# A decoder layer on one core: two VectorE copies of attention results moved ahead of other work, and TensorE's output projection moved ahead of one pair's products

## The chip, the cores and the metric

The kernel runs on one core of one Trainium2 chip. The metric is the device time of one execution in microseconds (us). Each kernel is run several times; medians and ranges are given. One further execution was taken by the hardware profiler, and all rows below come from it. A difference of about 0.5% or more can be told from no change here.

## The reference, cut to what matters

The input x is 8 sequences of 256 rows of 256 numbers. One decoder layer is computed in float32:

```python
# self-attention: 16 heads of 16, causal, window of 64
qkv = x @ W_qkv
scores = einsum(q, k) * SCALE + window_mask        # allowed: j <= i and j > i - 64
out = softmax(scores) @ v
x = layernorm(x + out @ W_out)
# cross-attention over 77 context rows, one head of 256
x = layernorm(x + softmax((x @ Wq + bq) @ (ctx @ Wk + bk).T / 16) @ (ctx @ Wv + bv))
# mixture of experts: 32 experts of 256 -> 128 -> 256, the best 4 of a sigmoid gate for each row
gates = sigmoid(x @ expert_sel.T); sel_val, sel_idx = top_k(gates, 4)
x = layernorm(x + sum over the 4 of gate * relu(x @ keys[e]) @ values[e])
```

## The kernel before, in words

All five engines run programs written by hand; each is strictly in the order of its code, and semaphores tie them together.

**Two phases.** The first treats one sequence per *round*. Round b holds the self-attention of sequence b (`att`), the projections of sequence b + 1 (`front`), the output projection, first norm and cross-attention of sequence b - 1 (`tail`, t1), and the second norm, the gates and the routing of sequence b - 2 (`late`, t2). Rounds 0 to 2 are written out, rounds 3 to 6 are the loop on each engine, rounds 7 to 9 are written out and have no `front`. GpSimd scatters the routed rows of sequence b - 3 to DRAM (`scatter`, L533), eight indirect DMAs a round. The second phase reads the routed rows back by expert, multiplies them, scatters the products and makes the last norm. The change touches nothing in it but one wait.

**Self-attention of a round.** The 256 queries are four blocks of 64 (`qb`), the heads two halves, so there are 8 groups g = 2 qb + r, of 4 head pairs each. A group passes through all engines:

- TensorE `score(b, qb)`: the mask (L671) and the products (L680) of groups 2 qb and 2 qb + 1 into two of three PSUM banks `bank_s`.
- VectorE `soft_max(b, g)`: the negated maximum (L1198).
- ScalarE `exps(b, g)`: the exponentials with their sums (L993).
- VectorE `invert(b, g)`: the reciprocals `rs` (L1205).
- GpSimd `scale(b, g)`: the probabilities times `rs` in SBUF (L523).
- TensorE `turn_probs(b, g)`: transposes into `bank_t` (L690); ScalarE copies them to SBUF (L1002).
- TensorE `attend(b, g)`: the products with the values into `bank_o` (L707). Groups 2 qb and 2 qb + 1 fill the two halves of the one bank.
- VectorE `gather(b, qb)`: the copy of `bank_o` into `att_t` (L1212).

There is only one `bank_o`, so `attend` of an even group waits for the `gather` of the pair before it:

```python
if r == 0:
    w(pe, att_done, b * NQ + qb)
```

and `gather` of a sequence's first pair also waits for the output projection of the sequence before it, which reads `att_t`:

```python
dve.wait_ge(pv_done, b * NG + 2 * qb + 2)
if qb == 0:
    w(dve, done["op"], b)
```

**What else stands around the change.** TensorE: `tail_op` (L656 with wo_sb) is the output projection of sequence b - 1; `late_x2t` (L639) transposes x2; `tail_cs` (L752, L757) makes the cross-attention scores. VectorE: `best_gates` (L1312 to L1316) turns gate logits to gates and takes the best; `cross_max` (L1263) takes the maxima of `tail_cs`; `best_experts` (L1327 to L1338) takes the indices; `copies` (L1299 to L1306) writes each row four times with its gate and its number into `xs`, SBUF to SBUF, for GpSimd's scatter, and waits until the scatters of all earlier sequences have landed; `rows` (L1347 to L1357) makes the places in DRAM; `cross_residual` (L1269, L1272 and the statistics) and `layer_norm2` follow in the next round.

Of the kernel before, what the change touches and what calls it, by code (L numbers as in the profile page):

```python
# [19 lines left out]
def decoder_layer(nc, x, ctx_in, w_qkv, w_out, wq, bq, wk, bk, wv, bv, expert_sel, keys, values, out, rows_dram, parts_dram):  # L20
    B, S, D = x.shape
# [3 lines left out]
    DC = D // P  # L25
# [26 lines left out]
    with ExitStack() as stack:  # L52
# [6 lines left out]
        def sem(name):  # L59
            return stack.enter_context(nc.semaphore(name))  # L60
# [106 lines left out]
        experts_in = sem("experts_in")  # L167
# [164 lines left out]
        def keys_of(qb):  # L332
            return (0, WIN) if qb == 0 else (WIN * (qb - 1), P)
# [247 lines left out]
        def _(pe):  # L581
# [102 lines left out]
            def turn_probs(b, g):  # L684
                kw = keys_of(g // 2)[1]
                n = b * NG + g
                pe.wait_ge(scaled, n + 1)
                w(pe, pt_done, n)
                for a in range(GP):
                    last = pe.transpose(bank_t[0:kw, a * P:a * P + P], pb[BANK_AT[g]][:, a * kw:a * kw + kw], ident[:])  # L690
                last.then_inc(t_done, 1)
# [44 lines left out]
            def tail_op(t1):  # L736

                pe.wait_ge(att_done, t1 * NQ + NQ)
                project_rows("op", t1 + 1, att_t, lambda k: wo_sb[:, k, :])
# [64 lines left out]
            def round_(b, att, front, tail, late):  # L804
                t1, t2 = b - 1, b - 2
                first, second = [isinstance(b, int) and b == i for i in range(2)]
                if att:
                    score(b, 1)
                    turn_probs(b, 0)
                if front:  # L810
                    front_xt(b + 1)
                if tail:
                    attend(t1, 7)
                if tail and not att:
                    pe.wait_ge(exp_done, B * NG)
                    keep_warm(1)

                if att:
                    turn_probs(b, 1)
                if front:  # L820
                    front_q(b + 1)
                if att:
                    attend(b, 0)

                if att:
                    score(b, 2)
                    turn_probs(b, 2)
                    attend(b, 1)
                if first:
                    make_context(0)  # L830
                    make_context(1)
                if tail:
                    tail_op(t1)
                if late:
                    late_x2t(t2)

                if att:
                    attend(b, 2)
                    turn_probs(b, 3)
                if first:  # L840
                    for i in range(2, 5):
                        make_context(i)
                if second:
                    make_context(SETUP)
                if late:
                    late_lg(t2)
                if late and not att:
                    keep_warm(1 if tail else 2)

                if att:  # L850
                    score(b, 3)
                    turn_probs(b, 4)
                    attend(b, 3)
                if first:
                    for i in range(5, 7):
                        make_context(i)
                if second:
                    make_context(SETUP + 1)
                if tail:
                    tail_x1t(t1)  # L860

                if front:
                    front_k(b + 1)
                if att:
                    turn_probs(b, 5)
                    attend(b, 4)
                if first:
                    for i in range(7, SETUP):
                        make_context(i)
                if second:  # L870
                    make_context(SETUP + 2)
                if tail:
                    tail_cs(t1)
                if tail and not att:
                    keep_warm(1)

                if att:
                    turn_probs(b, 6)
                    attend(b, 5)
                if front:  # L880
                    score(b + 1, 0)
                if tail:
                    tail_p2t(t1)
                if late:
                    late_rk(t2)
                if second:
                    make_context(SETUP + 3)

                if front:
                    if first:  # L890
                        pe.wait_ge(ctx_added, SETUP)
                    if second:
                        pe.wait_ge(ctx_added, PIECES)
                    front_v(b + 1)
                if att:
                    turn_probs(b, 7)
                    attend(b, 6)
                if tail:
                    tail_co(t1)
                if tail and not att:  # L900
                    keep_warm(3)
# [30 lines left out]
            pe.transpose(bank_s[1][0:1, 0:NTILES], tile_col[0:NTILES, 1:2], ident[0:NTILES, 0:NTILES]).then_inc(turned, 1)  # L932
            pe.wait_ge(tables, 2)
            keep_warm(10)
            pe.wait_ge(experts_in, 16 * 12)

            bank_x, bank_h, bank_y = bank_s, [bank_t, bank_m[0]], bank_m[1:]

# [212 lines left out]
        def _(dve):  # L1151
# [40 lines left out]
            def soft_max(b, g):  # L1192

                kw = keys_of(g // 2)[1]
                n = b * NG + g
                u = BANK_AT[g]
                dve.wait_ge(s_ready, n + 1)
                dve.tensor_reduce(mx[u][:], bank_s[u][:, 0:GP * kw].rearrange("p (a j) -> p a j", a=GP), AX.X, ALU.max,  # L1198
                                  negate=True).then_inc(mx_done, 1)
# [176 lines left out]
            def round_(b, att, front, tail, late):  # L1376
                t1, t2 = b - 1, b - 2
                first, second = [isinstance(b, int) and b == i for i in range(2)]

                if att:  # L1380
                    invert(b, 1)
                if tail and not att:
                    gather(t1, 3)
                if late:
                    cross_residual(t2)
                if att:
                    soft_max(b, 2)

                if tail and att:
                    gather(t1, 3)  # L1390
                if att:
                    keep_v(b)
                    invert(b, 2)
                    soft_max(b, 3)
                if late:
                    layer_norm2(t2)

                if att:
                    invert(b, 3)
                    soft_max(b, 4)  # L1400
                if first:
                    add_bias(0)
                    add_bias(1)

                if att:
                    gather(b, 0)
                    invert(b, 4)
                if tail:
                    out_residual(t1)
                if att:  # L1410
                    soft_max(b, 5)
                if first:
                    for i in range(2, 5):
                        add_bias(i)
                if second:
                    add_bias(SETUP)
                if tail:
                    layer_norm1(t1)

                if att:  # L1420
                    invert(b, 5)
                    soft_max(b, 6)
                if late:
                    best_gates(t2)
                if first:
                    for i in range(5, 7):
                        add_bias(i)
                if second:
                    add_bias(SETUP + 1)

                if att:
                    gather(b, 1)
                    invert(b, 6)
                    soft_max(b, 7)
                if front:
                    keep_k(b + 1)
                if first:
                    for i in range(7, SETUP):
                        add_bias(i)
                    bias_scores()  # L1440
                if second:
                    add_bias(SETUP + 2)
                if tail:
                    cross_max(t1)
                if late:
                    best_experts(t2)

                if att:
                    invert(b, 7)
                if front:  # L1450
                    soft_max(b + 1, 0)
                if late and not (att and not front):
                    copies(t2)
                if second:
                    add_bias(SETUP + 3)

                if att:
                    gather(b, 2)
                if front:
                    soft_max(b + 1, 1)  # L1460
                    invert(b + 1, 0)
                if late and att and not front:
                    copies(t2)
                if late:
                    rows(t2)

# [157 lines left out]
```

## Time and profile before

| | |
|---|---|
| time, median of 3 runs | 458.88 us (458.83 to 460.86) |
| profiled execution, its own time | 458.13 us |
| its span (first to last instruction) | 455.6 us |
| mean granted TensorE clock, share of full speed | 0.927 |
| busy share of the span: TensorE products / VectorE / ScalarE / GpSimd | 80% / 65% / 52% / 50% |

The span is the profiler's; the time of the same execution is 2.5 us more, which lies around it. The loop's rounds 3 to 6 lie between about 110 and 217 us of the span, round 7 up to about 243 us, rounds 8 and 9 and the tables up to about 290 us, and the second phase fills the rest. The busy shares are averages over stretches that are bounded by different engines.

### The profile page before, as it was taken

How to read it: one execution, taken by the hardware profiler on the slowest of the kernel's cores; microseconds unless marked ns; L12 is line 12 of the kernel's file. 1: busy time of each engine (PE TensorE's matmuls, PEld its weight loads, DVE VectorE, ACT ScalarE, POOL GpSimd, SP SyncE). 2: the span in 40 equal slices, each digit the busy share in tenths (PEclk: the TensorE clock that was granted, in tenths of full speed). 3: DMA queues.
4: the chain of work that ended last, by engine and by line, in shares of the span. 5: the costliest groups of instructions: out<-in, count | busy, mean ns of one | idle time of the engine just before them, and what ended most of it. 6: DMA issues, size and time to landing. Idle time of an engine off the chain costs nothing.

```text
span 455.6 us, 11338 instructions
## 1 busy us (share of the span) xinstructions
PE 366.2 (80%) x3341; PEld 283.9 (62%) x3341; DVE 297.3 (65%) x842; ACT 235.9 (52%) x908; POOL 227.3 (50%) x256
## 2 busy tenths in 40 slices
PE   5799999999999999999877777999998899880000
PEld 3666766787777877777654342698887778770000
DVE  3344553578786887878678653487777777770496
ACT  2264656586877768687682112265555455430036
POOL 7222221133746647375665356077777777776000
PEclk9999999999999999999899958999999999996555
DMA  7411615125462553536261122646665655620994
GB/s 175 119 48 25 177 40 158 36 50 153 139 182 93 146 158 97 157 109 183 80 209 59 46 82 81 178 144 186 192 180 183 189 175 178 194 71 0 375 405 141
DMA packets 60840, 63.71 MB, mean 140 GB/s; under 512 B 16425, under 2 KB 53638, under 8 KB 60811
## 3 DMA queue, kind: packets, MB, share of 16 engines
q1 hardware_dynamic: 53131, 46.48, 35.9%
q0 software_dynamic: 7680, 16.87, 10.3%
q8 instruction: 15, 0.25, 0.2%
q14 instruction: 14, 0.11, 0.1%
HBM read 35.94 MB, written 27.36 MB: 139 GB/s over the span
## 4 chain that ended last, share of the span: by engine, by line
PE 43%; DVE 18%; issue 14%; DMA 10%; POOL 7%; ACT 4%; SPq 2%; POOLq 1%; DVEq 0%; ACTq 0%
PE bank_m L647 6%; POOL parts L571 5%; PE bank_t L690 5%; PE bank_s L680 5%; PE bank_o L707 4%; PE bank_m L656 3%; PE bank_m L968 3%; DMA parts<-qx,xs 2%; PE bank_m L639 2%; ACT pb L993 2%; DVE xs L1306 2%; PE bank_s L948 2%; PE bank_m L959 2%; POOL rows L533 2%; PE bank_s L671 2%
## 5 line engine op out<-in xcount | busy, mean ns | idle before, releaser
L523 POOL TENSOR_TENSOR pb<-pb,rs 128x512 f32<-128x512 f32 (+1 forms) x64 | 59.7, 932 | 117.3 <-DVE rs L1205 117.1
L993 ACT ACTIVATE pb<-bank_s,mx 128x128 f32<-128x128 f32 (+1 forms) x256 | 87.0, 354 | 16.2 <-DVE mx L1198 15.4
L533 POOL DMA_INDIRECT rows<-xs,slot x56 | 55.6, 992 | 23.9 <-issue 14.0
L1002 ACT ACTIVATE pt<-bank_t 128x512 f32<-128x512 f32 (+1 forms) x64 | 38.4, 599 | 43.3 <-PE bank_t L690 43.1
L571 POOL DMA_INDIRECT parts<-qx,xs x48 | 47.3, 985 | 14.6 <-issue 13.4
L993 ACT ACTIVATION_READ_ACCUMULATOR pb<-bank_s,mx 128x1 f32 x256 | 52.7, 206 | 0.0
L690 PE MATMUL bank_t<-ident,pb 128*128 128x128 f32 (+1 forms) x256 | 41.0, 284 | 3.4 <-POOL pb L523 1.9
L1113 ACT ACTIVATE xt<-keys_sb 128x256 f32 x48 | 19.6, 409 | 46.4 <-PE bank_t L959 31.9
L1198 DVE TENSOR_REDUCE mx<-bank_s 128x4 f32<-128x512 f32 (+1 forms) x64 | 38.7, 606 | 3.6 <-PE bank_s L680 3.6
L680 PE MATMUL bank_s<-kt,qx 64*128 64x128 f32 (+1 forms) x512 | 36.0, 280 | 0.6 <-DMA qx<-qt 0.6
L680 PEld LDWEIGHTS bank_s<-kt,qx 64*128 64x128 f32 x512 | 35.3, 196 | 1.4 <-DMA qx<-qt 0.8
L647 PE MATMUL bank_m<-xt,wqkv_sb 128*128 128x256 f32 x128 | 34.5, 417 | 1.8 <-ACT xt L1006 1.0
L707 PE MATMUL bank_o<-pt,vw 128*32 128x64 f32 (+1 forms) x1024 | 27.6, 225 | 8.6 <-DVE att_t L1212 6.6
L690 PEld LDWEIGHTS bank_t<-ident,pb 128*128 128x128 f32 (+1 forms) x256 | 27.6, 135 | 11.0 <-issue 3.3
L1113 ACT ACTIVATE qt<-keys_sb 128x256 f32 x48 | 19.6, 408 | 26.8 <-PE bank_m L959 26.8
L571 POOL DMA_INDIRECT parts<-qx,xg x24 | 23.7, 986 | 18.9 <-DVE qx L1534 12.1
L707 PEld LDWEIGHTS bank_o<-pt,vw 128*32 128x32 f32 (+1 forms) x1024 | 17.7, 109 | 22.4 <-issue 16.9
L647 PEld LDWEIGHTS bank_m<-xt,wqkv_sb 128*128 128x128 f32 x128 | 25.3, 207 | 7.4 <-issue 3.3
L1534 DVE SCALAR_TENSOR_TENSOR qx<-bank_m,xs 128x256 f32<-128x256 f32 x48 | 21.0, 479 | 11.0 <-PE bank_m L968 9.3
L1205 DVE RECIPROCAL rs<-rsum 128x4 f32<-128x4 f32 x64 | 11.1, 174 | 25.6 <-ACT pb L993 23.5
L571 POOL DMA_INDIRECT parts<-qx,wqkv_sb x24 | 23.6, 984 | 7.3 <-issue 6.4
L716 PE MATMUL bank_s<-k2t,ident 128*128 128x512 f32 x44 | 26.0, 734 | 0.6 <-DVE exp_tab L1509 0.6
(207 smaller groups left out, 805.4 us busy)
## 6 DMA issues: line engine op xcount, KB each, us to landing
xs<-rows SPq DMA_DIRECT2D x48, 129.0 KB, 2.3
rows<-pad_rows SPq DMA_DIRECT2D x8, 516.0 KB, 7.0
keys_sb<-in_L_ffn_keys SPq DMA_DIRECT2D x16, 256.0 KB
values_sb<-in_L_ffn_values SPq DMA_DIRECT2D x8, 512.0 KB
keys_sb<-parts SPq DMA_DIRECT2D x8, 512.0 KB, 6.7
values_sb<-parts SPq DMA_DIRECT2D x8, 512.0 KB, 12.7
xg<-rows SPq DMA_DIRECT2D x24, 129.0 KB
wqkv_sb<-rows SPq DMA_DIRECT2D x24, 129.0 KB
```

Of the source, the lines that this page charges most:

```text
L523: pool.tensor_tensor(out=p3, in0=p3, in1=rs[u][:].unsqueeze(2).broadcast_to([P, GP, kw]), op=ALU.mult)\
L533: pool.indirect_dma_start(rows_dram, bass.IndirectOffsetOnAxis(ap=slot_of(b)[:, n:n + 1], axis=0), xs_of(b)[:, t, k, :], None).then_inc(sc ...
L571: pool.indirect_dma_start(parts_dram, bass.IndirectOffsetOnAxis(ap=xg[k][:, j, D:D + 1].bitcast(U32), axis=0), yb[k % RING][:, j, :], None ...
L647: last = pe.matmul(job_bank[job][:, c * S:c * S + S], weights(k, c), src[:, k, :], start=(k == 0), stop=(k == DC - 1))
L680: last = pe.matmul(banks[r][:, at:at + kw], qx[f, c * NQ + qb, 2 * a:2 * a + 2, :].rearrange("p h q -> p (h q)"), kt[f, c, k0:k0 + kw], st ...
L690: last = pe.transpose(bank_t[0:kw, a * P:a * P + P], pb[BANK_AT[g]][:, a * kw:a * kw + kw], ident[:])
L707: last = pe.matmul(bank_o[a * VC:a * VC + VC, r * WIN:r * WIN + WIN], vw[0:kw, window, a // 2 * GP + 2 * r + a % 2, h, :], pt[g % 2][0:kw, ...
L716: pe.matmul(bank_s[1][:], ident[:], k2t[:, 0, 0:512], start=True, stop=True)
L993: ins = act.activation(pb[u][:, f], bank_s[u][:, f], ACT.Exp, bias=mx[u][:, a:a + 1], accum_out=rsum[u][:, a:a + 1])
L1002: act.activation(pt[g % 2][0:kw, :], bank_t[0:kw, :], ACT.Copy).then_inc(pt_done, 1)
L1113: act.activation(expert_keys[k % 2][:, j, :], keys_sb[:, bass.ds(e, 1), :, :].rearrange("p a c f -> p (a c f)"), ACT.Copy)
L1198: dve.tensor_reduce(mx[u][:], bank_s[u][:, 0:GP * kw].rearrange("p (a j) -> p a j", a=GP), AX.X, ALU.max, negate=True).then_inc(mx_done, 1)
```

## The change

Three orders change, and one wait's number.

1. VectorE: `gather(b, 1)` is issued right behind `soft_max(b, 6)`, ahead of `best_gates`; before, it stood behind it.
2. VectorE: `gather(b, 2)` is issued ahead of `copies`; before, it stood behind it in the rounds with `front` (in round 7 it was ahead already).
3. TensorE: `tail_op` is issued ahead of `attend(b, 1)`; before, it stood behind it.
4. TensorE's wait ahead of the second phase is for all 24 loads of expert weights and not for 12.

```diff
                 if att:
                     score(b, 2)
                     turn_probs(b, 2)
+                if tail:
+                    tail_op(t1)
+                if att:
                     attend(b, 1)
                 if first:
                     make_context(0)
                     make_context(1)
-                if tail:
-                    tail_op(t1)
                 if late:
                     late_x2t(t2)
...
-            pe.wait_ge(experts_in, 16 * 12)
+            pe.wait_ge(experts_in, 16 * B * (DC + 1))
...
                 if att:
                     invert(b, 5)
                     soft_max(b, 6)
+                    gather(b, 1)
                 if late:
                     best_gates(t2)
...
                 if att:
-                    gather(b, 1)
                     invert(b, 6)
                     soft_max(b, 7)
...
                 if front:
                     soft_max(b + 1, 0)
-                if late and not (att and not front):
+                if att:
+                    gather(b, 2)
+                if late:
                     copies(t2)
...
-                if att:
-                    gather(b, 2)
                 if front:
                     soft_max(b + 1, 1)
                     invert(b + 1, 0)
-                if late and att and not front:
-                    copies(t2)
                 if late:
                     rows(t2)
```

VectorE's instructions of the loop around `best_gates`, before (att_t<-bank_o is `gather`, ex, gates and top_v are `best_gates`):

```order
L1198 TENSOR_REDUCE mx<-bank_s 128x4
L1312 TENSOR_SCALAR ex<-ex 128x64
L323 ISA
L1313 RECIPROCAL gates<-ex 128x64
L323 REGISTER_ALU
L1316 MAX top_v<-gates 128x8 x2
L323 REGISTER_ALU
L1212 COPY att_t<-bank_o 128x2x64
L1205 RECIPROCAL rs<-rsum 128x4
```

And the same place in the changed kernel, whose lines below the diff have numbers one higher:

```order
L1199 TENSOR_REDUCE mx<-bank_s 128x4
L1213 COPY att_t<-bank_o 128x2x64
L1313 TENSOR_SCALAR ex<-ex 128x64
L323 ISA
L1314 RECIPROCAL gates<-ex 128x64
L323 REGISTER_ALU
L1317 MAX top_v<-gates 128x8 x2
L323 REGISTER_ALU
L1206 RECIPROCAL rs<-rsum 128x4
```

The copy went from behind the two MAX to ahead of the first gate instruction. VectorE's instructions of the loop around `copies`, before (all xs and row_id instructions are `copies`):

```order
L1205 RECIPROCAL rs<-rsum 128x4
L1197 REGISTER_ALU
L1198 TENSOR_REDUCE mx<-bank_s 128x4
L287 REGISTER_ALU
L1299 TENSOR_SCALAR xs<-top_v 128x8
L1301 COPY xs<-row_id 128x8
L1302 ISA
L1303 TENSOR_SCALAR row_id<-row_id 128x8
L1306 COPY xs<-x 128x4x256 x2
L1212 COPY att_t<-bank_o 128x2x64
L1197 REGISTER_ALU
L1198 TENSOR_REDUCE mx<-bank_s 128x4
```

And in the changed kernel:

```order
L1206 RECIPROCAL rs<-rsum 128x4
L1198 REGISTER_ALU
L1199 TENSOR_REDUCE mx<-bank_s 128x4
L1213 COPY att_t<-bank_o 128x2x64
L287 REGISTER_ALU
L1300 TENSOR_SCALAR xs<-top_v 128x8
L1302 COPY xs<-row_id 128x8
L1303 ISA
L1304 TENSOR_SCALAR row_id<-row_id 128x8
L1307 COPY xs<-x 128x4x256 x2
L1198 REGISTER_ALU
L1199 TENSOR_REDUCE mx<-bank_s 128x4
```

The copy went from behind the five xs and row_id instructions to ahead of them. TensorE's instructions of the loop around the output projection, before (L656 is `tail_op`, L707 `attend`, L639 `late_x2t`):

```order
L690 MATMUL bank_t<-ident,pb 128x128 x4
L707 MATMUL bank_o<-pt,vw 32x64 x8
L738 ISA
L656 MATMUL bank_m<-wo_sb,att_t 128x256 x4
L780 ISA
L639 MATMUL bank_m<-ident,x 128x128 x4
L287 REGISTER_ALU
L707 MATMUL bank_o<-pt,vw 32x64 x8
```

And in the changed kernel:

```order
L690 MATMUL bank_t<-ident,pb 128x128 x4
L738 ISA
L656 MATMUL bank_m<-wo_sb,att_t 128x256 x4
L707 MATMUL bank_o<-pt,vw 32x64 x8
L780 ISA
L639 MATMUL bank_m<-ident,x 128x128 x4
L287 REGISTER_ALU
L707 MATMUL bank_o<-pt,vw 32x64 x8
```

The four products of `tail_op` and the eight of `attend(b, 1)` changed places; what is ahead of them and behind them is the same.

## Rows read from the trace of the kernel before

**Rows 1.** Waits, 102 to 209 us: waiting engine and line, releaser, total, times, longest.
```profile
PE bank_o L707 <- DVE att_t L1212: 4.1, 11, 0.4
```

**Rows 2.** Timeline of TensorE in one loop round: start, us, line, operation, [idle before].
```profile
144.30 0.43 PE L707 MATMUL bank_o<-pt,vw 64*32 64x64 f32 x16
144.66 1.99 PE L656 MATMUL bank_m<-wo_sb,att_t 128*128 128x256 f32 x8
146.49 0.60 PE L639 MATMUL bank_m<-ident,x 128*128 128x128 f32 x4
147.37 0.43 PE L707 MATMUL bank_o<-pt,vw 128*32 128x64 f32 x16 [0.29 <-DVE att_t L1212]
...
154.70 0.43 PE L707 MATMUL bank_o<-pt,vw 128*32 128x64 f32 x16 [0.42 <-DVE att_t L1212]
...
155.52 1.01 PE L757 MATMUL bank_m<-ctx_room,x1t 128*128 x8
156.50 0.63 PE L690 MATMUL bank_t<-ident,pb 128*128 128x128 f32 x4
...
157.54 1.00 PE L680 MATMUL bank_s<-kt,qx 64*128 64x64 f32 x16
...
161.72 0.43 PE L707 MATMUL bank_o<-pt,vw 128*32 128x64 f32 x16 [0.43 <-DVE att_t L1212]
```

**Rows 3.** Timeline of VectorE in the same round.
```profile
139.96 0.66 DVE L1198 TENSOR_REDUCE mx<-bank_s 128x4 f32<-128x512 f32 x1
...
146.79 0.29 DVE L1212 COPY att_t<-bank_o 128x128 f32<-128x128 f32 x1 [1.21 <-issue]
147.26 0.18 DVE L1205 RECIPROCAL rs<-rsum 128x4 f32<-128x4 f32 x1 [0.18 <-ACT pb L993]
...
152.24 0.65 DVE L1312 TENSOR_SCALAR ex<-ex 128x64 f32<-128x64 f32 x1
...
156.57 0.32 DVE L1263 TENSOR_REDUCE cneg<-bank_m 128x2 f32<-128x154 f32 x1 [1.00 <-PE bank_m L757]
...
158.43 0.17 DVE L1205 RECIPROCAL rs<-rsum 128x4 f32<-128x4 f32 x1
158.59 0.42 DVE L1198 TENSOR_REDUCE mx<-bank_s 128x4 f32<-128x256 f32 x1
158.94 0.81 DVE L1299 TENSOR_SCALAR xs<-top_v 128x8 f32<-128x8 f32 x1
...
161.14 0.28 DVE L1212 COPY att_t<-bank_o 128x128 f32<-128x128 f32 x1
...
166.70 0.66 DVE L1198 TENSOR_REDUCE mx<-bank_s 128x4 f32<-128x512 f32 x1
```

**Rows 4.** Timeline of GpSimd in the same round.
```profile
151.80 1.03 POOL L523 TENSOR_TENSOR pb<-pb,rs 128x512 f32<-128x512 f32 x1 [0.98 <-DVE rs L1205]
...
154.31 0.97 POOL L533 DMA_INDIRECT rows<-xs,slot  x1 [0.30 <-issue]
155.31 1.05 POOL L523 TENSOR_TENSOR pb<-pb,rs 128x512 f32<-128x512 f32 x1
158.68 1.04 POOL L523 TENSOR_TENSOR pb<-pb,rs 128x512 f32<-128x512 f32 x1 [2.33 <-DVE rs L1205]
```

**Rows 5.** Timeline of TensorE in round 2, which has no scatters.
```profile
102.00 1.01 PE L757 MATMUL bank_m<-ctx_room,x1t 128*128 128x77 f32 x8
102.84 0.60 PE L690 MATMUL bank_t<-ident,pb 128*128 128x128 f32 x4
```

**Rows 6.** Timeline of VectorE: the first instruction of `copies` in rounds 2 and 7.
```profile
106.29 0.17 DVE L1299 TENSOR_SCALAR xs<-top_v 128x8 f32<-128x8 f32 x1
...
239.20 0.41 DVE L1299 TENSOR_SCALAR xs<-top_v 128x8 f32<-128x8 f32 x1 [0.56 <-DMA rows<-xs,slot]
```

**Rows 7.** Windows: stretch, us, busy of PE, PEld, DVE, ACT, POOL, then PEclk, DMA share, GB/s.
```profile
217.00:222.00 5.00, 2.95 (x60) 2.07 (x58) 3.87 (x16) 2.75 (x12) 2.59 (x3) 1.00 0.17 59
222.00:225.20 3.20, 3.20 (x26) 2.56 (x28) 2.99 (x9) 1.82 (x9) 2.64 (x3) 0.50 0.46 119
```

## The prediction, made before the changed kernel was run

> **What bounds the kernel now.** I read the waits first, over the loop's rounds: TensorE waits for the gathers 4.1 us in 11 places [rows 1]. That is what the two moved copies address, so the question is whether those waits lie on the path that sets the length of a round. I then read the timelines of TensorE, VectorE and GpSimd in one loop round side by side. A round takes 26.74 us, from `soft_max(b, 2)` at 139.96 to the same one at 166.70 [rows 3].
>
> TensorE waits before `attend(b, 2)` (0.29 us), `attend(b, 4)` (0.42) and `attend(b, 6)` (0.43) [rows 2]. Where nothing waits, an instruction starts a little ahead of the modelled end of the one before it (the products at 144.30 end at 144.73, the next start at 144.66), so the last two waits take about 0.5 us each.
>
> But another wait hides behind the second. `tail_cs` ends at 155.52 + 1.01 = 156.53 and `turn_probs(b, 6)` starts at 156.50, 0.03 us ahead of that end [rows 2]. In round 2, where nothing is late, the same pair overlaps by 103.01 - 102.84 = 0.17 us [rows 5]. So 0.14 us of waiting lies there, although no view lists it. It is for GpSimd: `scale(b, 6)` ends at 155.31 + 1.05 = 156.36 [rows 4], and 0.14 us from GpSimd's end to TensorE's start gives 156.50. In front of `scale(b, 6)` GpSimd is busy without a gap worth the name from `scale(b, 5)` at 151.80 on, with two scatters between [rows 4]. Upstream of that the chain runs over exponentials, maxima and reciprocals back to `soft_max(b, 2)`: VectorE's reciprocals wait for ScalarE, as `invert(b, 4)` does, 0.18 us [rows 3]. None of it passes through a gather.
>
> Downstream, `turn_probs(b, 6)` leads to `score(b + 1, 0)`, which ends at 158.54 [rows 2], then VectorE has `soft_max(b + 1, 0)` at 158.59, and works through `copies`, `gather(b, 2)`, `rows` and `cross_residual` to `soft_max(b + 1, 2)` at 166.70 [rows 3], where the circle closes. **The circle** is thus 139.96 to 156.50 (16.54 us, mostly ScalarE, VectorE, GpSimd), 2.09 us of TensorE, and 8.11 us of VectorE. What shortens a round has to shorten one of these.
>
> **The first moved copy, `gather(b, 1)`.** The copy occupies VectorE about 0.2 us. Moved ahead of L1312 it should cost nothing: L1312 takes 0.65 us, from 152.24 to 152.89, and `scale(b, 5)` on GpSimd ends at 152.83 [rows 3, 4]. The same thing is seen on L1299: 0.81 us, from 158.94 to 159.75, while `scale(b, 7)` runs until 159.72 [rows 3, 4], against 0.17 us in round 2 with GpSimd idle [rows 6]. So VectorE's instructions that read and write SBUF stand still until GpSimd's multiplication is over, while the maximum from PSUM at 158.59, which overlaps the same `scale(b, 7)`, does not. The gather reads PSUM and fits into such a stall.
>
> The Trainium skill (SBUF — State Buffer, section "SBUF: two separate sides") has the rule: a GpSimd instruction and a VectorE instruction in a two-port mode or with two SBUF inputs exclude each other for a whole instruction. By that rule the gather in the stall would be free, by a rule of plain issue order it would cost its 0.2 us, and the trace agrees with the first by the stalls that end with GpSimd's.
>
> TensorE's wait before `attend(b, 4)` then goes, and `tail_cs` ends 0.49 us earlier, at 156.04. `turn_probs(b, 6)` does not follow: it stays at 156.50 behind `scale(b, 6)`, and the 0.49 us become a wait there. But `cross_max`, idle 1.00 us for `tail_cs` until 156.57 [rows 3], goes to 156.08, and with it `best_experts` and `invert(b, 7)`, from 158.43 to 157.94. So `scale(b, 7)` runs from 158.19 to 159.23 instead of 158.68 to 159.72.
>
> **The second moved copy, `gather(b, 2)`.** `soft_max(b + 1, 0)` stays at 158.59 (it needs the score). Before, L1299 starts at 158.94 and stalls to 159.75; after, the gather goes in at 158.94, L1299 at 159.14, and it stalls only to about 159.27, as `scale(b, 7)` ends at 159.23. If the GpSimd end had not moved, L1299 would end at 159.75 as before. So two terms on the circle: the gather no longer adds its time, 161.34 - 161.14 = **0.20 us**, because it lies in the stall, and the stall is shorter by 0.49 less a little for the gather's own start, about **0.40 us** (bounds: 0 if `invert(b, 7)` does not move, 0.48 if all of it comes through). 0.60 us a round together. TensorE follows: its 0.5 us at `attend(b, 6)` are gained and needed, since by its own work it would reach `attend(b + 1, 0)` about 0.7 us earlier and VectorE's circle allows 0.6. `copies` waits for the landing of the scatters; the last one is issued at 154.31 [rows 4] and copies start at 158.94 without a wait, so some tenths earlier should still do; only round 7 shows a wait for it, 0.56 us [rows 6].
>
> **`tail_op` ahead of `attend(b, 1)`.** Before, `gather(b, 0)` waits for `tail_op` (144.66 + 1.99 = 146.65, gather at 146.79) [rows 2, 3]. After, it waits for `attend(b, 1)`, which now ends last: the projection takes 146.49 - 144.66 = 1.83 us of the array from 144.30, the pair's products start at 146.13 and end 0.43 later at 146.56. A gain of 0.09 us, which ends at `invert(b, 4)`: that waits for ScalarE at 147.26 anyway, and the gather is over at 147.08. So 0 on the circle (bounds: +0.1 to -0.1 us a round). In round 1, where no transposes cover it, perhaps 0.1 us once.
>
> **The wait for 24 loads.** The last loads are issued in round 7 and the wait stands ahead of the second phase, tens of microseconds later: 0.
>
> **Sum.** The stretch from `turn_probs(b, 6)` to the next `soft_max(b + 1, 2)` with both terms occurs after rounds 3, 4, 5 and 6: 4 x 0.60 = 2.4 us. (Round 2 has no scatters and L1299 does not stall there, 0.17 us [rows 6], so the gather costs its time ahead of `copies` instead of behind: 0.) In round 7 `gather(b, 2)` was ahead already, but `gather(b, 1)` moves `invert(b, 7)` and GpSimd ahead, and L1299's 0.41 us at 239.20 [rows 6] should become 0.17: 0.24. With 0.1 from round 1: 2.7 us. Against its own time the profiled execution goes from 458.13 to 455.4 and its span from 455.6 to 452.9; the median was 458.88, 0.75 above the profiled execution, so I forecast 458.88 - 2.7 = **456.2 us**.
>
> **Rivals.**
> - *TensorE bounds the round, and all its gather waits come back.* For it: TensorE is busy almost all the round. Against: the missing overlap at `turn_probs(b, 6)`. It would give 0.49 + 0.50 + 0.09 = 1.1 us in each of 4 rounds and some 0.7 in round 7: 5.1 us, 453.8. Chance 0.12.
> - *The wait only changes its place.* The wait at `turn_probs(b, 6)` takes the first 0.5 us, and `invert(b, 7)` or something between does not come earlier, so only 0.20 us a round remains, or the 0.20 goes too since the gather finds no stall. 4 x 0.20 + 0.3 = 1.1 us, 457.8; with nothing at all 458.9. Chance 0.28.
> - *Slower: the clock.* In 222.0 to 225.2 the granted clock was 0.50 of full speed, the 1.2 GHz level, after five us in which TensorE was busy for 2.95 at full clock [rows 7]. 26 products took all of 3.20 us there; about 1.4 us of it would not have been taken at 2.4 GHz, an estimate from half of the busy time. The change gathers TensorE's idle time at one place in the round, before `turn_probs(b, 6)` (0.14 + 0.49 us). If the clock fell there in each loop round, 4 x 1.4 - 2.7 = 2.9 us more: 461.8. It decides from two such falls on (2.8 against 2.7). Against it: TensorE does the same work in a shorter round, so its idle share falls. Chance 0.07. The Trainium skill (TensorE: Matmul & The Clock Gate, Part 1) describes the same two levels and ties the lower one to low activity.
> - My forecast: 0.53.
>
> **How the numbers follow.** The forecast's own spread is 4 x (0.4 to 0.7) + 0.1 to 0.5, so 1.7 to 3.3 us, 455.6 to 457.2. The range takes in both rivals on the faster and the neutral side: 453.6 to 458.9. About 0.5%, 2.3 us, is what can be told from no change, so "faster" needs 456.6 or less: the first rival and some four fifths of the forecast, 0.55; "same" 0.38; "slower" 0.07.
>
> **What the trace after would show.** `attend(b, 4)` and `attend(b, 6)` without a wait; idle time of about 0.6 us before `turn_probs(b, 6)`, put down to `scale(b, 6)`; `invert(b, 7)` finished before `soft_max(b + 1, 0)` can start, which then waits for the score; L1299 (now L1300) at 0.1 to 0.3 us instead of 0.81; loop rounds of 26.1 us; `gather(b, 0)` still waited for by `attend(b, 2)`. Wrong would be a stall of L1300 still near 0.6 us, a wait of `copies` for the scatters in the loop, rounds under 25.8 us, or a clock under full speed within the loop.

## The result

The changed kernel takes **454.14 us** (median of 4 runs, 453.42 to 454.78) against 458.86 (4 runs, 457.17 to 460.86): a ratio of 0.9895, interval 0.9852 to 0.9938. Forecast was 456.2, range 453.6 to 458.9. Two later comparisons gave 455.96 against 458.29 (0.9949, 0.9918 to 0.9981) and 454.46 against 458.31 (0.9897, 0.9866 to 0.9928). So the gain is 2.3 to 4.7 us by medians; the three profiled spans are 451.9, 453.8 and 452.7, on average 2.8 below the 455.6 of before.

The head of the profile after (busy us, share of the span, instructions):

```profile
span 451.9 us, 11338 instructions
PE 364.5 (81%) x3341; PEld 283.5 (63%) x3341; DVE 293.1 (65%) x842; ACT 235.2 (52%) x908; POOL 227.3 (50%) x256
```

TensorE's timeline after, in the same loop round as [rows 2], and `turn_probs(b, 6)` in rounds 3 and 6 at its two ends (line numbers of VectorE's code are one higher than before):

```profile
128.66 0.63 PE L690 MATMUL bank_t<-ident,pb 128*128 128x128 f32 x4 [0.52 <-POOL pb L523]
...
142.50 1.89 PE L656 MATMUL bank_m<-wo_sb,att_t 128*128 128x256 f32 x8
144.33 0.43 PE L707 MATMUL bank_o<-pt,vw 64*32 64x64 f32 x16
...
152.51 0.43 PE L707 MATMUL bank_o<-pt,vw 128*32 128x64 f32 x16
...
153.26 1.01 PE L757 MATMUL bank_m<-ctx_room,x1t 128*128 x8
154.80 0.63 PE L690 MATMUL bank_t<-ident,pb 128*128 128x128 f32 x4 [0.52 <-POOL pb L523]
...
159.52 0.43 PE L707 MATMUL bank_o<-pt,vw 128*32 128x64 f32 x16
...
206.98 0.63 PE L690 MATMUL bank_t<-ident,pb 128*128 128x128 f32 x4 [0.52 <-POOL pb L523]
```

`attend(b, 4)` and `attend(b, 6)` (152.51, 159.52) wait for nothing, and a wait of 0.52 us for `scale(b, 6)` stands before `turn_probs(b, 6)`. Three rounds take 206.98 - 128.66 = 78.32 us, 26.11 each; before, 209.97 - 129.70 = 80.27, 26.76 each, from these two rows of its timeline:

```profile
129.70 0.63 PE L690 MATMUL bank_t<-ident,pb 128*128 128x128 f32 x4
...
209.97 0.63 PE L690 MATMUL bank_t<-ident,pb 128*128 128x128 f32 x4
```

TensorE's waits say the same in sums (100 to 206 us: total, times, longest), beside the 4.1 us of [rows 1]:

```profile
PE bank_t L690 <- POOL pb L523: 1.6, 3, 0.5
PE bank_o L707 <- DVE att_t L1213: 0.5, 2, 0.3
```

VectorE's timeline after, against [rows 3]:

```profile
138.26 0.66 DVE L1199 TENSOR_REDUCE mx<-bank_s 128x4 f32<-128x512 f32 x1
...
144.97 0.29 DVE L1213 COPY att_t<-bank_o 128x128 f32<-128x128 f32 x1 [1.09 <-PE bank_o L707]
145.56 0.18 DVE L1206 RECIPROCAL rs<-rsum 128x4 f32<-128x4 f32 x1 [0.30 <-ACT pb L994]
...
150.54 0.28 DVE L1213 COPY att_t<-bank_o 128x128 f32<-128x128 f32 x1
150.73 0.45 DVE L1313 TENSOR_SCALAR ex<-ex 128x64 f32<-128x64 f32 x1
...
154.31 0.32 DVE L1264 TENSOR_REDUCE cneg<-bank_m 128x2 f32<-128x154 f32 x1 [0.37 <-PE bank_m L757]
...
156.18 0.17 DVE L1206 RECIPROCAL rs<-rsum 128x4 f32<-128x4 f32 x1
156.89 0.42 DVE L1199 TENSOR_REDUCE mx<-bank_s 128x4 f32<-128x256 f32 x1 [0.54 <-PE bank_s L680]
157.23 0.28 DVE L1213 COPY att_t<-bank_o 128x128 f32<-128x128 f32 x1
157.43 0.17 DVE L1300 TENSOR_SCALAR xs<-top_v 128x8 f32<-128x8 f32 x1
...
164.36 0.66 DVE L1199 TENSOR_REDUCE mx<-bank_s 128x4 f32<-128x512 f32 x1
```

GpSimd's timeline after, against [rows 4]:

```profile
150.10 1.03 POOL L523 TENSOR_TENSOR pb<-pb,rs 128x512 f32<-128x512 f32 x1 [0.97 <-DVE rs L1206]
...
152.61 0.97 POOL L533 DMA_INDIRECT rows<-xs,slot  x1 [0.30 <-issue]
153.60 1.05 POOL L523 TENSOR_TENSOR pb<-pb,rs 128x512 f32<-128x512 f32 x1
156.43 1.04 POOL L523 TENSOR_TENSOR pb<-pb,rs 128x512 f32<-128x512 f32 x1 [1.78 <-DVE rs L1206]
```

Count each event from its own `soft_max(b, 2)` (139.96 before, 138.26 after):

| event | before | after |
|---|---|---|
| `turn_probs(b, 6)` starts | 16.54 | 16.54 |
| `cross_max` starts | 16.61 | 16.05 |
| `invert(b, 7)` starts | 18.47 | 17.92 |
| `soft_max(b + 1, 0)` starts | 18.63 | 18.63 |
| first instruction of `copies` ends | 19.79 | 19.34 |
| next `soft_max(b + 1, 2)` starts | 26.74 | 26.10 |

The first four rows go the way that was forecast: `turn_probs(b, 6)` and `soft_max(b + 1, 0)` do not move by a hundredth, the branch over `tail_cs` comes 0.55 us earlier, where 0.49 was forecast. The stall ends 0.45 us earlier with `gather(b, 2)` inside it, and the 0.20 us of the copy are gone from behind: 0.65.

Where the whole 3.7 us of span went, from marks in both traces: 0.67 in the first 47 us (below), 0.23 in round 1, 0.01 up to `soft_max(2, 2)`, 0.35 in round 2, 2.39 in the loop (`soft_max(3, 2)` to `soft_max(7, 2)`, 106.51 us before and 104.12 after), 0.26 from there to the tables of the second phase, and -0.21 after them. In the repeats the loop takes 103.92 and 103.93.

### The profile page after: what moved, and what is told of

Same layout as the page of the kernel before. It is cut to its first block, busy times and chain, and to the rows that moved or that the text cites. A ratio compares the mean times of both kernels' runs of the same rounds, so it can differ in the third digit from the quotient of the medians.

```text
span 451.9 us, 11338 instructions
## 1 busy us (share of the span) xinstructions
PE 364.5 (81%) x3341; PEld 283.5 (63%) x3341; DVE 293.1 (65%) x842; ACT 235.2 (52%) x908; POOL 227.3 (50%) x256
## 4 chain that ended last, share of the span: by engine, by line
PE 32%; issue 20%; POOL 18%; DVE 13%; DMA 10%; ACT 2%; SPq 2%; POOLq 1%; DVEq 0%; ACTq 0%
POOL rows L533 7%; POOL pb L523 6%; POOL parts L571 4%; PE bank_t L690 4%; PE bank_s L680 3%; PE bank_m L647 3%; PE bank_m L969 3%; DMA parts<-qx,wqkv_sb 2%; PE bank_o L707 2%; PE bank_s L949 2%; PE bank_m L656 2%; DMA parts<-qx,xs 2%; PE bank_m L960 2%; DMA wqkv_sb<-rows 2%; PE bank_m L639 1%
## 5 line engine op out<-in xcount | busy, mean ns | idle before, releaser
L647 PE MATMUL bank_m<-xt,wqkv_sb 128*128 128x256 f32 x128 | 32.7, 401 | 1.6 <-ACT xt L1007 0.8
L707 PE MATMUL bank_o<-pt,vw 128*32 128x64 f32 (+1 forms) x1024 | 28.1, 227 | 3.6 <-DVE att_t L1213 1.8
L707 PEld LDWEIGHTS bank_o<-pt,vw 128*32 128x32 f32 (+1 forms) x1024 | 17.7, 110 | 18.0 <-issue 14.2
L647 PEld LDWEIGHTS bank_m<-xt,wqkv_sb 128*128 128x128 f32 x128 | 24.2, 199 | 6.9 <-issue 3.3
L1516 DVE COPY x1t<-bank_s 128x512 f32<-128x512 f32 x24 | 16.5, 687 | 16.1 <-PE bank_s L949 15.9
```

The source lines that it names most:

```text
L647: last = pe.matmul(job_bank[job][:, c * S:c * S + S], weights(k, c), src[:, k, :], start=(k == 0), stop=(k == DC - 1))
L707: last = pe.matmul(bank_o[a * VC:a * VC + VC, r * WIN:r * WIN + WIN], vw[0:kw, window, a // 2 * GP + 2 * r + a % 2, h, :], pt[g % 2][0:kw, ...
```

## Experiments

Kernels that ran beside one another share their runs of the kernel before. "Round" is the distance of `turn_probs(b, 6)` between rounds 3 and 6, divided by three: 26.76 before, and 26.11, 26.12 and 26.12 in the three profiles of the changed kernel. It repeats to about 0.01 us, where medians move by a microsecond or two, so it is what I judge by.

### One part at a time

Four kernels of one comparison (kernel before: 458.29). The first moves only `gather(b, 1)`; it and the next two also wait for the 24 loads.

```diff
                     soft_max(b, 6)
+                    gather(b, 1)
...
-                    gather(b, 1)
                     invert(b, 6)
```

> Only gather(b, 1) is moved ahead of best_gates (and the wait for 24 loads is in). Circle theory (GpSimd's stall of VectorE and the chain through scale(b, 6) set the round): invert(b, 7) comes 0.5 us earlier, so L1299's stall of 0.81 us shrinks to about 0.35, and a loop round takes about 26.3 us, 4 x 0.45 = 1.8 us less in all; turn_probs(b, 6) shows a wait of about 0.5 us for scale(b, 6). Rival (TensorE bounds the round): 0.49 us a round too, but with no wait before turn_probs(b, 6), and L1299's stall without part in it. Rival (the wait only changes its place): 26.7 us a round, no gain.

Round 26.21, 456.15 us, ratio 0.9939 (0.9912 to 0.9967): 0.55 us a round, and 1.97 in the loop. The wait before `turn_probs(b, 6)` is there (0.52 us for `scale(b, 6)`), and L1299 takes 0.27 us, not 0.81. VectorE's timeline of this kernel:

```profile
158.19 0.42 DVE L1198 TENSOR_REDUCE mx<-bank_s 128x4 f32<-128x256 f32 x1 [0.54 <-PE bank_s L680]
158.53 0.27 DVE L1299 TENSOR_SCALAR xs<-top_v 128x8 f32<-128x8 f32 x1
```

The second moves only `gather(b, 2)`:

```diff
-                if late and not (att and not front):
+                if att:
+                    gather(b, 2)
+                if late:
                     copies(t2)
...
-                if att:
-                    gather(b, 2)
...
-                if late and att and not front:
-                    copies(t2)
```

> Only gather(b, 2) is moved ahead of copies. Circle theory: the gather lies in L1299's stall, whose end stays with scale(b, 7), so a round gets 0.20 us shorter, 0.8 us in all, although TensorE's wait of 0.43 us before attend(b, 6) is gone altogether; L1299 takes about 0.6 us. Rival (TensorE bounds the round): 0.5 us a round, 2.0 in all.

Round 26.57, 457.89 us, ratio 0.9977 (0.9952 to 1.0003): 0.19 us a round, the length of the copy and not of TensorE's wait. VectorE's timeline:

```profile
158.82 0.42 DVE L1198 TENSOR_REDUCE mx<-bank_s 128x4 f32<-128x256 f32 x1
159.16 0.28 DVE L1212 COPY att_t<-bank_o 128x128 f32<-128x128 f32 x1
159.36 0.63 DVE L1299 TENSOR_SCALAR xs<-top_v 128x8 f32<-128x8 f32 x1
```

The copy goes into the stall and L1299 loses that much of its own: 0.63 instead of 0.81 us. Before `attend(b, 4)` TensorE still waits 0.42 us.

The third moves only `tail_op`:

```diff
+                if tail:
+                    tail_op(t1)
+                if att:
                     attend(b, 1)
...
-                if tail:
-                    tail_op(t1)
```

> Only tail_op is moved ahead of attend(b, 1). Circle theory: a loop round stays at 26.7 us, since gather(b, 0) still ends before invert(b, 4) can start; in round 1, where nothing lies between, 0.1 to 0.25 us once. Rival (the earlier gather(b, 0) helps TensorE, which bounds): 0.1 us a round or more, 0.5 us in all.

Round 26.76, 458.04 us, ratio 0.9986 (0.9959 to 1.0012): nothing in the loop. By the round the parts give 0.55 + 0.19 + 0 = 0.74 us, and all of them together 0.65. The difference is the cover: with `gather(b, 1)` moved, only 0.27 - 0.17 = 0.10 us of stall is left in L1299, so of the 0.20 us of the second copy 0.10 are hidden and not all.

The fourth is the changed kernel again:

> The changed kernel once more, for a narrower interval and for how far its start differs from run to run. In the profiles shown so far 0.67 us of the 3.7 us lay in the first 25 us of the span, where the change has no part. Circle theory: 4 loop rounds give 2.6 us, round 1 0.2, round 7 0.4, so 3.2 us between the kernels, ratio about 0.993; if the ratio of 0.9895 of the first four pairs of runs is the change's, something beyond the loop gives 1.6 us more.

Round 26.12, 455.96 us, ratio 0.9949 (0.9918 to 0.9981); profiled execution 457.33, span 453.8. The loop repeats; the first 47 us do not. In the first profile of the changed kernel eight products took 1.97 us there, and in this one 3.75, as before. Both rows are from TensorE's timeline, first the first profile, then this one:

```profile
10.22 1.97 PE L647 MATMUL bank_m<-xt,wqkv_sb 128*128 128x256 f32 x8 [0.78 <-ACT qt L1025]
```

```profile
10.04 3.75 PE L647 MATMUL bank_m<-xt,wqkv_sb 128*128 128x256 f32 x8 [0.78 <-ACT qt L1025]
```

The 0.67 us at the start are thus not a fixed part of the change: this execution of the changed kernel is as late there as the kernel before. Their cause stays open: the granted clock of 10 to 14 us reads 1.00 in all three traces. Of the 8 profiles of kernels with all the changes, 5 have the 1.97 us and 3 have 3.75; the 6 profiles of the other kernels all have 3.69 to 3.75. Whether the change makes the short start more frequent is not shown.

### Is `turn_probs(b, 6)` on the path? One extra product behind `tail_cs`

In the loop rounds of the changed kernel:

```diff
+                if not isinstance(b, int):
+                    pe.wait_ge(freed["k"], b + 2)
+                    for i in range(1):
+                        pe.matmul(bank_m[1][:, 0:256], ident[:], k2t[:, 0, 0:256], start=True, stop=True)
                 if att:
                     turn_probs(b, 6)
```

> The changed kernel with one extra 128x256 product of TensorE (about 0.43 us, its result is never read) between tail_cs and turn_probs(b, 6), in the loop rounds alone. Circle theory: TensorE has 0.52 us of waiting there, plus the hidden overlap, so a loop round stays at 26.1 us and the wait for scale(b, 6) falls to about 0.1. Rival (TensorE bounds the round): 26.5 us a round.

Round 26.09, 453.05 us (one run). TensorE's timeline:

```profile
153.57 0.64 PE L880 MATMUL bank_m<-k2t,ident 128*128 128x256 f32 x2
154.26 0.63 PE L690 MATMUL bank_t<-ident,pb 128*128 128x128 f32 x4
```

The product takes the place of the wait and costs nothing: TensorE has that much room after the change.

The same product in the kernel before:

> The kernel before (with the wait for 24 loads) with the same extra product at the same place. Circle theory: only 0.14 us of hidden waiting lies there, so a round grows from 26.7 by about 0.3 to 27.0 us. Rival (no wait for scale(b, 6) before the change): by the full 0.43.

**This missed.** Round 26.72, not 27.0, although `turn_probs(b, 6)` does start 0.34 us later after its `soft_max(b, 2)` (16.88 us against 16.54; one run, 460.14 us). GpSimd's timeline and then VectorE's show why:

```profile
158.92 1.04 POOL L523 TENSOR_TENSOR pb<-pb,rs 128x512 f32<-128x512 f32 x1 [2.32 <-DVE rs L1209]
```

```profile
159.15 0.42 DVE L1202 TENSOR_REDUCE mx<-bank_s 128x4 f32<-128x256 f32 x1 [0.32 <-PE bank_s L680]
159.49 0.49 DVE L1303 TENSOR_SCALAR xs<-top_v 128x8 f32<-128x8 f32 x1
159.90 0.16 DVE L1305 COPY xs<-row_id 128x8 int32<-128x8 int32 x1
```

`soft_max(b + 1, 0)` is 0.32 us late, and the stall of `copies` is shorter by the same 0.32 (0.49 us, not 0.81), since it ends with `scale(b, 7)` at 158.92 + 1.04 = 159.96. So in the kernel before the path did not run through the score. What ends the stall is the other branch, over `tail_cs`, `cross_max`, `best_experts`, `invert(b, 7)` and `scale(b, 7)`; the score's branch had the stall as its slack. That the other branch was the path is tested next.

### Shortening that branch alone

The kernel before, with `invert(b, 7)` put ahead of the last reduction of `best_experts`:

```diff
-            def best_experts(t2):
+            def best_experts(t2, between=None):
...
+                if between is not None:
+                    between()
...
-                    best_experts(t2)
...
+                    best_experts(t2, (lambda: invert(b, 7)) if att else None)
+                elif att:
                     invert(b, 7)
```

> The kernel before (with the wait for 24 loads), no gather and no projection moved, only invert(b, 7) ahead of the reduction to picked. Stall theory (in the kernel before the round is set by tail_cs, cross_max, invert(b, 7), scale(b, 7) and the stall of L1299, not by turn_probs(b, 6)): scale(b, 7) comes 0.5 us earlier, L1299 takes 0.2 to 0.35 us instead of 0.81, a loop round falls from 26.7 to 26.2 or 26.3 us. Rival (the circle through scale(b, 6) and turn_probs(b, 6) binds): the stall shrinks as well and the gain is the same; the two differ in the kernel with the extra product, not here. Rival (TensorE's gather waits bound the round): 26.7 us.

Round 26.26, 456.56 us (one run): 0.50 us a round with no gather moved. TensorE's timeline, `attend(b, 4)` and `attend(b, 6)`:

```profile
154.24 0.43 PE L707 MATMUL bank_o<-pt,vw 128*32 128x64 f32 x16 [0.42 <-DVE att_t L1212]
...
160.78 0.43 PE L707 MATMUL bank_o<-pt,vw 128*32 128x64 f32 x16
```

GpSimd's timeline and VectorE's:

```profile
157.71 1.04 POOL L523 TENSOR_TENSOR pb<-pb,rs 128x512 f32<-128x512 f32 x1 [1.79 <-DVE rs L1205]
```

```profile
157.45 0.18 DVE L1205 RECIPROCAL rs<-rsum 128x4 f32<-128x4 f32 x1
157.54 0.57 DVE L1340 TENSOR_REDUCE picked<-onehot 128x64 bf16<-128x256 f32 x1
158.15 0.42 DVE L1198 TENSOR_REDUCE mx<-bank_s 128x4 f32<-128x256 f32 x1
158.49 0.28 DVE L1299 TENSOR_SCALAR xs<-top_v 128x8 f32<-128x8 f32 x1
```

The wait before `attend(b, 4)` stands at 0.42 us as before, and still nearly all that `gather(b, 1)` brings (0.55) is there: what counted was when `scale(b, 7)` ends, and the stall of `copies` was on the path. The wait before `attend(b, 6)` went by itself, since its gather stood behind that stall. By this kernel alone the 0.50 us could be TensorE's, from that wait; but moving `gather(b, 2)` alone removes the same wait and gave 0.19.

### What bounds the round after the change

If it is `scale(b, 6)`, with two scatters ahead of it, then moving one away should shorten the round. First one scatter behind it:

```diff
-                    scatter(b - 3, 6, 8)
+                    scatter(b - 3, 6, 7)
                 scale(b, 6)
+                if late:
+                    scatter(b - 3, 7, 8)
                 scale(b, 7)
```

> The changed kernel with the second of the two scatters between scale(b, 5) and scale(b, 6) moved behind scale(b, 6). Circle theory: scale(b, 6) and turn_probs(b, 6) come up to 0.66 us earlier and the wait of 0.52 goes, but scale(b, 7) does not move, since invert(b, 7) hangs on tail_cs; the first instruction of copies then runs into its stall again (0.17 to about 0.6 us), so a round stays within 0.15 us of 26.1. Simple theory (scale(b, 6) is what bounds, whatever follows gives its time back): 25.6 us a round.

**This missed.** Round 26.64, 456.96 us (one run). GpSimd's timeline and VectorE's:

```profile
154.03 1.01 POOL L533 DMA_INDIRECT rows<-xs,slot  x1 [0.16 <-issue]
```

```profile
156.75 0.28 DVE L1215 COPY att_t<-bank_o 128x128 f32<-128x128 f32 x1
157.91 0.17 DVE L1302 TENSOR_SCALAR xs<-top_v 128x8 f32<-128x8 f32 x1 [0.88 <-DMA rows<-xs,slot]
```

The wait before `turn_probs(b, 6)` went and the scores came earlier, but `copies` overwrites what the last scatter reads and now waits 0.88 us for its landing, 157.91 - 154.03 = 3.9 us after its issue. The loop rounds of this kernel are uneven, 26.65, 26.55 and 26.72 us. With `invert(b, 7)` moved as well:

> As the kernel with the scatter moved, and invert(b, 7) ahead of the reduction to picked, which brings scale(b, 7) 0.5 us earlier. Circle theory: the stall does not come back, and 0.3 to 0.5 us a loop round are gained, 25.6 to 25.8 us, unless copies then waits for the last scatter's landing; 1.2 to 2.0 us less than the changed kernel in all. Rival (VectorE's own work binds there): no change from 26.1.

Round 26.68 (26.87, 26.76 and 26.42), 456.15 us, ratio 0.996 (0.9929 to 0.9991): the landing still ends the wait of `copies`, 1.05 us, so the other move brings nothing clear of that unevenness. VectorE's timeline:

```profile
158.07 0.18 DVE L1302 TENSOR_SCALAR xs<-top_v 128x8 f32<-128x8 f32 x1 [1.05 <-DMA rows<-xs,slot]
```

The right way to move a scatter was forward, ahead of `scale(b, 5)`, where GpSimd idles for 0.97 us (GpSimd's row at 150.10 above):

```diff
-                    scatter(b - 3, 5, 6)
+                    scatter(b - 3, 5, 7)
                 scale(b, 5)
...
-                    scatter(b - 3, 6, 8)
+                    scatter(b - 3, 7, 8)
                 scale(b, 6)
```

> The changed kernel with one scatter moved from behind scale(b, 5) to ahead of it, so that one stands between scale(b, 5) and scale(b, 6) and the last one lands earlier. turn_probs(b, 6) comes up to 0.66 us earlier and copies does not wait for a landing, but the first instruction of copies stalls again behind scale(b, 7) (to about 0.6 us): a round stays at 26.0 to 26.1 us. If the stall plays no part: 25.7.

Round 26.00, 455.32 us (one run). `turn_probs(b, 6)` no longer waits, and the bound goes back to the other branch, as VectorE's timeline shows:

```profile
156.29 0.28 DVE L1213 COPY att_t<-bank_o 128x128 f32<-128x128 f32 x1
156.49 0.53 DVE L1300 TENSOR_SCALAR xs<-top_v 128x8 f32<-128x8 f32 x1
```

The stall of `copies` is back (0.53 us) and ends with `scale(b, 7)`. So both branches together:

> The same with invert(b, 7) ahead of the reduction to picked: scale(b, 7) is over when copies begins. A loop round of 25.6 to 25.8 us instead of 26.1, 1.2 to 2.0 us less than the changed kernel over the loop, limited by the work of TensorE and by the copies of the queries. If the scatters' landing still holds copies, or scale(b, 5) comes too late: 26.1 or more.

Round **25.68**, **452.81 us**, ratio 0.9899 (0.9862 to 0.9935), span 449.9: the shortest round and the lowest median of all. VectorE's timeline:

```profile
156.85 0.42 DVE L1199 TENSOR_REDUCE mx<-bank_s 128x4 f32<-128x256 f32 x1
157.19 0.28 DVE L1213 COPY att_t<-bank_o 128x128 f32<-128x128 f32 x1
157.39 0.16 DVE L1300 TENSOR_SCALAR xs<-top_v 128x8 f32<-128x8 f32 x1
```

Neither a wait for the score nor a stall of `copies` is left. Further up in the round a stall has grown instead: L1313, which took 0.45 us in the changed kernel, takes 0.88 here, from 151.16 until `scale(b, 5)` is over. Beside it ran the changed kernel once more:

> The changed kernel a third time, beside the kernel with the scatter and the reciprocal moved. Against the kernel before a ratio of 0.993 to 0.995 is expected, as the loop, round 1 and round 7 give 3.2 us in the profiles.

Round 26.12, 454.46 us, ratio 0.9897 (0.9866 to 0.9928). The round repeats, but **the ratio missed** what was expected from the profiles, 0.993 to 0.995: the medians differ by 3.85 us, the profiles of the loop by 2.58. Where the rest comes from is not shown; this profile has the long start, like the kernel before. The intervals of the two overlap, so by whole times the combined version is not shown to be faster than the changed kernel; by the round it is, 0.44 us in each.

## Why the prediction was right, and the step of it that failed

**`gather(b, 1)`: the mechanism held.** Its copy lies in GpSimd's stall: L1313 takes 0.45 us instead of 0.65 with the copy ahead of it. The 0.49 us at TensorE became a wait of 0.52 before `turn_probs(b, 6)`, which itself stayed at 16.54 us, and `invert(b, 7)` came 0.55 us earlier (forecast 0.49). The missing overlap of 0.14 us in [rows 2, 5] was read rightly as a wait for GpSimd.

**`gather(b, 2)`: 0.20 forecast, 0.19 alone.** The other term, 0.40 for the shorter stall, measured 0.45 in the timelines above and 0.55 when `gather(b, 1)` is moved alone. The prediction's own working gives 159.75 - 159.27 = 0.48 us for this term, which it then put at 0.40 for the gather's start; the start costs the stall's end nothing. Together 0.64 to 0.65 a round where 0.60 was forecast; the loop gained 2.39, 2.59 and 2.58 us where 2.4 was forecast.

**The step that failed is "the circle".** The prediction put the kernel before's circle through `scale(b, 6)`, `turn_probs(b, 6)` and the score, and then took the shortened stall as a term on it. The extra product in the kernel before showed that `turn_probs(b, 6)` had at least the added 0.34 us to spare (0.32 us of stall, 0.49 - 0.17, still stood behind it): `soft_max(b + 1, 0)` came first, but `copies` behind it stood still until `scale(b, 7)` was over, whenever it started. What set the round was the branch over `tail_cs` and `invert(b, 7)`, and `gather(b, 1)` is valuable because TensorE's wait before `attend(b, 4)` lay on that branch. The score's branch is the bound only after the change, and by little: with its wait removed (`scatter_ahead`) the round gets 0.12 us shorter before the stall is back. The number came out because both branches meet in the same stall, and the term was costed by what ends it; an edit that helped the score's branch alone would have been mispriced by this circle.

**`tail_op`: 0 in the loop, as forecast.** `gather(b, 0)` comes 2.93 us after `turn_probs(b, 2)` (144.97 - 142.04) and before came 3.05 after it (146.79 - 143.74), but `invert(b, 4)` stands at 3.52 us in both. `attend(b, 2)` still has its wait, 0.22 to 0.30 us in the four loop rounds. Round 1 was mis-sized: from the first mask product at 47.5 us to `attend(1, 2)` it takes 13.75 us before and 13.52 with `tail_op` moved, 0.23 and not 0.1. Round 2 was not forecast at all: 25.76 to 25.95 us in the five profiles of kernels without the move, 25.45 to 25.63 in the nine with it, a gain of about 0.3 us. TensorE's wait there for the landing of the queries is 0.33 us after and 0.62 before; why the queries come earlier is not settled.

**Round 7: 0.24 forecast, not to be told.** L1300's own time went from 0.41 to 0.17 us, the number of the forecast, but it does so without the forecast's reason too: with `tail_op` alone moved it also takes 0.17 us (at 238.63). And the wait for the scatters in front of it grew from the 0.56 us of [rows 6] to 1.33:

```profile
235.45 0.17 DVE L1300 TENSOR_SCALAR xs<-top_v 128x8 f32<-128x8 f32 x1 [1.33 <-DMA rows<-xs,slot]
```

From `soft_max(7, 2)` to the tables takes 55.17 us before, and 54.91, 54.76 and 55.13 in the three profiles of the changed kernel, while the three one-part kernels show 54.1 to 56.4. A term of 0.24 us cannot be seen in that.

**The wait for 24 loads: 0 as forecast**, in that the kernel with `tail_op` and this wait, and nothing else, has nearly the span of before, 455.4 against 455.6. No kernel has this wait alone.

**The rivals.** TensorE as the bound (453.8) is out, although the first median, 454.14, lies nearer to it than to the forecast: its mechanism would make `gather(b, 2)` alone worth 0.5 us a round, which gave 0.19, and would make the changed kernel pay for one more product, which cost it nothing. That the wait only changes its place is half true, but `invert(b, 7)` did come earlier. The clock did not fall in the loop: the granted clock reads 1.00 in each of its four rounds, 111.9 to 216.0 us. One of them (the window from 138.26 to 164.36 us: busy of PE, PEld, DVE, ACT, POOL, then granted clock, DMA share, GB/s):

```profile
138.26:164.36 26.10, 24.74 (x306) 20.02 (x307) 20.38 (x71) 19.82 (x86) 15.42 (x16) 1.00 0.50 141
```

The clock rival's price was too low by its own working: half of the 3.20 us in [rows 7] is 1.6 and not 1.4, which would make it 462.6 and not 461.8. Its chance and the forecast do not hang on that.

**The total.** Forecast was a profiled span of 452.9; the three are 451.9, 453.8 and 452.7, mean 452.8. That they meet to 0.1 us is luck: the three spread over 1.9 us, the gains of rounds 1 and 2 were larger than forecast, and the 0.24 of round 7 cannot be seen. The first median is 2.1 us under the forecast; 0.67 us of the profiled execution's gain is the start, about 0.5 what rounds 1 and 2 gave beyond the forecast, and the rest is not traced to anything; the three medians of the changed kernel are 454.14, 455.96 and 454.46.

## What to carry to other kernels

When an instruction stalls until another engine's instruction is over, its start is not on the path and its end is: follow back from what ends the stall. A wait removed from one engine is worth what the branch behind it is worth, and two branches that meet in one stall must be shortened together. Work on PSUM that must be done anyway is free when it is put in front of an SBUF instruction that would stand still, as far as that instruction's stall lasts.

## What the runs showed of the hardware

- Some of VectorE's SBUF instructions stand still for GpSimd's 1.04 us multiplication: an instruction of 0.17 us took 0.81, 0.63, 0.53, 0.49 or 0.28, each time so that it ended with that multiplication, while maxima and copies that read PSUM (0.42 and 0.28 us) ran inside it. That agrees with the Trainium skill (SBUF — State Buffer, section "SBUF: two separate sides"), where the shared port is the place at which the two engines contend. Not every instruction on SBUF does it: in round 7 of the changed kernel two index searches over the gates (L1328, at 231.88 and 232.04) took their usual 0.18 us inside a multiplication from 231.63 to 232.68, while the cast behind them (L1334, at 232.26) took 0.46 us instead of 0.17 and ended with it; and the reduction to `picked` (157.54, 0.57 us) above ended inside the one that ran from 157.71 to 158.75.
- Where `copies` waits for the last scatter in the loop, it goes on 3.9 us after that scatter's issue (157.91 - 154.03) in one kernel and 4.1 us (158.07 - 153.99) in another, 3.7 to 4.2 over the eight rounds of the two; in round 7 it was 2.9 to 6.5 us in different kernels. So in the loop the last one must be issued about 4 us ahead of the instruction that overwrites its source.
- A wait that no view lists can show as a missing overlap with the modelled end of the matmul before: 0.17 us where nothing waits, 0.03 where 0.14 us did. After the change the same pair shows the wait openly, 0.52 us.
- The same eight products took 1.97 or 3.75 us at 10 us into the kernel in two executions of one kernel, at a granted clock of 1.00 in both records. No run here explains it.
